# A new order of steps for four engines, and three score products and a value product of the first attention on GpSimd

**Profile.** How to read it: one execution, slowest core, us unless ns; L and a number is a source line. 1 busy time by engine, 2 the same in 40 slices (tenths; PEclk the granted TensorE clock), 3 DMA queues, 4 the chain that set the end, 5 groups by cost and what they waited for, 6 DMA issues and landing times.

```text
span 410.9 us, 8515 instructions; the slowest of 8 cores (401.8 to 410.9 us)
## 1 busy us (share of the span) xinstructions
...
## 2 busy tenths in 40 slices
...
GB/s 174 202 98 0 2 1 2 0 2 287 239 2 2 2 3 0 2 0 0 92 128 108 2 0 2 0 2 2 2 2 1 2 2 2 2 0 4 2 3 13
DMA packets 13999, 14.23 MB, mean 35 GB/s; under 512 B 6619, under 2 KB 11336, under 8 KB 13640
## 3 DMA queue, kind: packets, MB, share of 16 engines
...
...
## 4 chain that ended last, share of the span: by engine, by line
PE 50%; DVE 14%; issue 6%; ACT 6%; SPq 4%; DMA 1%; POOL 1%; ACTq 0%; DVEq 0%; POOLq 0%
PE P L962 7%; PE P L137 4%; SPq L130 4%; PE P L970 4%; PE P L1668 3%; PE P L530 3%; PE P L898 2%; PE P L919 2%; DVE s L1362 2%; PE P L1677 2%; PE P L1060 2%; PE P L1062 2%; PE P L932 2%; PE P L1758 2%; DMA c<-in_L2x_wo 1%
## 5 line engine op out<-in xcount | busy, mean ns | idle before, releaser
L137 PE MATMUL P<-none 128*128 128x512 bf16 x242 | 61.6, 401 | 0.0
L137 PEld LDWEIGHTS P<-none 128*128 128x128 bf16 x242 | 24.5, 103 | 27.1 <-issue 6.4
L1362 DVE TENSOR_REDUCE s<-P 128x4 f32<-128x616 f32 x32 | 24.0, 793 | 12.2 <-PE P L1021 12.0
L962 PE MATMUL P<-s,arena 128*128 128x256 f32 x128 | 28.7, 380 | 0.0
L962 PEld LDWEIGHTS P<-s,arena 128*128 128x128 f32 x128 | 24.2, 190 | 3.4 <-DVE s L1305 0.2
L1270 DVE TENSOR_REDUCE s<-P 128x2 f32<-128x768 f32 (+3 forms) x22 | 23.8, 1117 | 2.4 <-PE P L882 2.3
L1127 ACT ACTIVATE s<-P 128x1024 f32<-128x1024 f32 x20 | 20.1, 1026 | 9.3 <-PE P L898 6.4
L1584 PE MATMUL P<-all_o_wq,pack 128*128 128x128 f32 x2 | 0.8, 486 | 26.8 <-DMA all_o_rhs<-in_L3f_rhs 26.8
L1982 DVE CUSTOM_DVE_ANT_0 P<-P,arena 128x256 f32<-128x256 f32 (+1 forms) x32 | 17.0, 587 | 5.5 <-PE P L1668 5.4
L1847 ACT ACTIVATE s<-P,s 128x256 f32<-128x256 f32 (+1 forms) x32 | 16.7, 585 | 3.5 <-DVE s L1982 2.9
L1668 PE MATMUL P<-early,s 128*128 128x256 bf16 (+1 forms) x96 | 17.4, 326 | 0.6 <-ACT s L1836 0.3
...
## 6 DMA issues: line engine op xcount, KB each, us to landing
arena<-in_L0m_w SPq DMA_DIRECT2D x1, 2048.0 KB, 10.0
...
arena<-in_L0x_outs SPq DMA_DIRECT2D x1, 640.0 KB, 13.4
all_w<-in_L2m_w SPq DMA_DIRECT2D x1, 640.0 KB, 4.9
...
```

The costliest lines, as they stand in the source:

```text
L137: nc.tensor.matmul(G["P"][:, bank, :].rearrange("p (n c) -> p n c", n=4), G["none"][:], G["none"][:].unsqueeze(1).to_broadcast([128, 4, 12 ...
L962: m = mm(P[:, bank, HALF * half:HALF * half + HALF], w1[:, e, half * 512 + h * 128:half * 512 + h * 128 + 128], hm[b][:, e], start=e == 0, ...
L1362: ops.tensor_reduce(nm[b][:, t, 8 * h + 4 * pg:8 * h + 4 * pg + 4].rearrange("p (i e) -> p e i", e=2), P[:, bank:bank + 2, 0:2 * LK].rearr ...
```

**Starting point.**

- median of 3 runs: 411.88 us (409.41 to 412.29)
- profiled execution: 412.69 us; span of its slowest core 410.9 us, of the others 401.8 to 410.6
- busy share of the span: TensorE 84%, VectorE 64%, ScalarE 41%, GpSimd 22%
- 8.0 to 26.7 us: TensorE 0.00 us busy, VectorE 1.24 us, ScalarE and GpSimd 0.00 us; transfers 193 GB/s
- 33.2 to 50.0 us: TensorE 15.72 us busy, VectorE 9.44, ScalarE 6.42, GpSimd 4.02
- 50.0 to 75.0 us: TensorE 23.93 us busy, VectorE 24.33, ScalarE 3.03, GpSimd 0.00
- granted TensorE clock: 1.00 to 200 us, 0.86 from 200 to 250, 0.93 from 250 to 300, 1.00 to 350, 0.94 to the end

**Reference program.**

```python
        kv_c = kv @ w_kv_comp
        qc = q @ w_q_down
        q_nope = (qc @ w_q_up).reshape(b, lq, H, HD)
        q_rope = (qc @ w_q_rope).reshape(b, lq, H, R)
        q_rope = _rope(q_rope, jnp.arange(lq)[None, :, None])
        k_nope = (kv_c @ w_k_up).reshape(b, lk, H, HD)
        k_rope = _rope(kv_c @ w_k_rope, jnp.arange(lk)[None, :])
        v = (kv_c @ w_v_up).reshape(b, lk, H, HD)
        scale = 1.0 / np.sqrt(HD + R).astype(np.float32)
        scores = (jnp.einsum('bqhd,bkhd->bhqk', q_nope, k_nope) + jnp.einsum('bqhr,bkr->bhqk', q_rope, k_rope)) * scale
        k_idx = jnp.arange(lk)[None, None, :]
        q_seg = seg_id[:, :, None]
        good = (k_idx <= q_seg) & (k_idx >= q_seg - LOOKBACK)
        neg = jnp.finfo(scores.dtype).min
        scores = jnp.where(good[:, None, :, :], scores, neg)
        attn = jax.nn.softmax(scores, axis=-1)
        out = jnp.einsum('bhqk,bkhd->bqhd', attn, v).reshape(b, lq, H * HD)
        return out @ w_out
```

**Modification.** The whole list is another permutation of nearly the same steps, with other banks. `pw.o` is no longer the first step of TensorE but comes after the seventh `G.w` step (`G.w.22`). Three score products (02, 12, 32) are `gv` and `pp` instead of `pm`, and the value product of tile 1 is `ap` instead of `av`. The matmuls without use are 242 in both lists, in 28 groups instead of 30. The product of a GpSimd step is written over its own input, `gs`, instead of into a buffer of `prod`. The middle and the tail keep their steps and their engines; their order and banks differ throughout.

```diff
@@ -148,68 +148,68 @@
-STEPS = """pn.w pw.o@0 dm.18.0@1 cx.w@1 xt.w@2 cc.w xc.w cp.w dm.4.1@3 pk.w@3 kf.w nw.w@4 oh.w tb.w.0@1 sw.w tb.w.1@2 te.w.0 rw.w fl.w.0@1 te.w.1 ms.m zq.f.0
-    fl.w.1@2 fe.w.0 rt.w zm.m.0 fe.w.1 qc.w dm.5.2@3 ga.w.0@3 cn.a cn.t cn.m ga.w.1@1 ge.w.0 wf.w@2 ge.w.1 rg.w.0 ga.w.2@1 we.w ga.w.3@2 ge.w.2 gp.m
-    gt.w.0@1 ge.w.3 pw.m@3 kt.w.0 gt.w.1@4 rg.w.1 cw.m G.w.02@6 kt.w.1 G.w.00@2 pm.w.02 ps.w.02 G.w.12@4 pm.w.00 G.w.01@6 pm.w.12 ps.w.00 gt.w.2@1 pre.t@2
-    kt.w.2 pm.w.01 G.w.22@4 pc.t ps.w.12 ps.w.01 G.w.11@2 pm.w.22 G.w.10@6 pm.w.11 ps.w.22 gt.w.3@1 G.w.21@2 kt.w.3 ps.w.11 pm.w.10 G.w.31@4 pm.w.21
-    G.w.30@6 ps.w.10 ps.w.21 G.w.32@2 s1.w.0 g2.t@1 pm.w.31 ew.w.0 gc.t s2.w.0 G.w.20@4 ps.w.31 pm.w.20 av.w.0 ps.w.20 dm.12.3@1 ot.w.0@1 av.w.1 pm.w.30
-    ot.w.1@4 oe.w.0 pm.w.32 ps.w.30 ps.w.32 ow.w.0@1 oe.w.1 s1.w.1 ow.w.1@2 xw.w.0 ew.w.1 xw.w.1 s2.w.1 cen.f.0@3 fs.f.0 av.w.3 var.f.0@1 ro2.f.0 av.w.2
...
-    o.o.0@2 x.o.0 sm.o.1.r va.o.1.b n.q.0@1 sq.q.0 rs.q.0 nr.o.1.r qa.q.0 dm.16.28@2 va.o.1.r tq.q.0@2 on.o.1 cq.q.0 o.o.1@3 pr.q.0@0 x.o.1 yr.q.0 n.q.1@2
-    sq.q.1 rs.q.1 qa.q.1 dm.17.29@3 tq.q.1@3 cq.q.1 pr.q.1@0 yr.q.1""".split()
+STEPS = """pn.w dm.19.0@0 cx.w@0 xt.w@1 cc.w xc.w cp.w dm.4.1@2 pk.w@2 kf.w tb.w.0@0 tb.w.1@1 te.w.0 oh.w nw.w@2 te.w.1 sw.w rt.w dm.5.2@0 fl.w.0@0 zm.m.0 rw.w
+    fl.w.1@1 fe.w.0 ms.m zq.f.0 ga.w.1@4 fe.w.1 qc.w ga.w.0@5 ge.w.1 cn.m cn.t wf.w@4 cn.a ge.w.0 rg.w.0 ga.w.3@5 we.w ga.w.2@4 ge.w.3 gt.w.0@5 ge.w.2
+    gt.w.1@0 kt.w.0 rg.w.1 kt.w.1 G.w.00@2 gp.m G.w.10@0 pm.w.00 ps.w.00 G.w.11@2 pm.w.10 G.w.02@4 pm.w.11 ps.w.10 G.w.01@0 gv.w.02 ps.w.11 pp.w.02
+    gt.w.2@2 pm.w.01 G.w.12@4 kt.w.2 ps.w.01 G.w.22@0 gv.w.12 ps.w.02 pp.w.12 pw.o@2 pw.m@3 pm.w.22 pre.t@4 cw.m ps.w.22 G.w.20@0 pc.t ps.w.12 g2.t@3
+    pm.w.20 gt.w.3@4 gc.t G.w.21@6 kt.w.3 s1.w.0 ps.w.20 ew.w.0 G.w.30@0 s2.w.0 G.w.32@4 pm.w.21 ap.w.1 av.w.0 G.w.31@6 gv.w.32 ps.w.21 ot.w.0@3 pm.w.30
+    pm.w.31 pp.w.32 ps.w.30 ot.w.1@0 oe.w.0 ps.w.31 ps.w.32 s1.w.1 ow.w.0@1 oe.w.1 xw.w.0 ew.w.1 ow.w.1@3 s2.w.1 xw.w.1 av.w.2 dm.2.3@0 cen.f.0@0 fs.f.0
+    var.f.0@1 av.w.3 ot.w.2@3 ro2.f.0 ro.f.0 fz.f.0 yz.f.0 cv.f.0 ot.w.3@1 oe.w.2 p.f.0.0@0 oe.w.3 ow.w.2@3 xr.f.0.0 ow.w.3@1 p.f.0.1@4 xw.w.2 xw.w.3
+    cen.f.1@3 cn.c xr.f.0.1 zm.m.1 fs.f.1 var.f.1@0 zq.f.1 f1.f.0 ro2.f.1 zk.c zk.a ro.f.1 fz.f.1 table.f f2.f.0 fr1.f.0 cv.f.1 fr2.f.0 f5.f.0 dm.20.4@1
+    p.f.1.0@1 yz.f.1 p.f.1.1@0 xr.f.1.0 t1.f.0.0@3 tf.f.0.0@4 xr.f.1.1 c1.f.0.0 tf.f.0.1@5 t1.f.0.1@1 f1.f.1 cf.f.0.0 cf.f.0.1 dm.2.5@0 R.f.0.010@6 f2.f.1
...
+    sm.o.1.r n.q.0@6 sq.q.0 rs.q.0 nr.o.1.r qa.q.0 dm.13.26@0 va.o.1.r tq.q.0@0 on.o.1 cq.q.0 o.o.1@1 pr.q.0@7 x.o.1 yr.q.0 n.q.1@0 sq.q.1 rs.q.1 qa.q.1
+    dm.17.27@1 tq.q.1@1 cq.q.1 pr.q.1@2 yr.q.1""".split()
@@ -408,8 +408,8 @@
     pv, on, wo = [sb(f"pv{t}", [128, 3, H, 32]) for t in range(QT)], sb("on", [128, 4, T]), sb("wo", [128, 4, C])
     pooled = sorted(s[2] for s in S.of("pool") if s[0] == "pp")
     own = sorted(s[2] for s in S.of("dve") if s[0] == "pm")
-    gs, prod = [sb(f"gs{i}", [128, H, R]) for i in range(len(pooled))], [sb(f"prod{i}", [128, H, R]) for i in range(3 + len(pooled))]
-    buffer = lambda n: prod[3 + pooled.index(n)] if n in pooled else prod[own.index(n) % 3]
+    gs, prod = [sb(f"gs{i}", [128, H, R]) for i in range(len(pooled))], [sb(f"prod{i}", [128, H, R]) for i in range(3)]
+    buffer = lambda n: gs[pooled.index(n)] if n in pooled else prod[own.index(n) % 3]
     pair = lambda u: slice(2 * u, 2 * u + 2)
```

More of the change, by code:

```diff
@@ L148, in route_top @@
     link(dve, nc.vector.tensor_tensor(hot, eq, top.unsqueeze(2).to_broadcast(wide), ALU.is_equal), step)
-STEPS = """pn.w pw.o@0 dm.18.0@1 cx.w@1 xt.w@2 cc.w xc.w cp.w dm.4.1@3 pk.w@3 kf.w nw.w@4 oh.w tb.w.0@1 sw.w tb.w.1@2 te.w.0 rw.w fl.w.0@1 te.w.1 ms.m zq.f.0
-    fl.w.1@2 fe.w.0 rt.w zm.m.0 fe.w.1 qc.w dm.5.2@3 ga.w.0@3 cn.a cn.t cn.m ga.w.1@1 ge.w.0 wf.w@2 ge.w.1 rg.w.0 ga.w.2@1 we.w ga.w.3@2 ge.w.2 gp.m
-    gt.w.0@1 ge.w.3 pw.m@3 kt.w.0 gt.w.1@4 rg.w.1 cw.m G.w.02@6 kt.w.1 G.w.00@2 pm.w.02 ps.w.02 G.w.12@4 pm.w.00 G.w.01@6 pm.w.12 ps.w.00 gt.w.2@1 pre.t@2
-    kt.w.2 pm.w.01 G.w.22@4 pc.t ps.w.12 ps.w.01 G.w.11@2 pm.w.22 G.w.10@6 pm.w.11 ps.w.22 gt.w.3@1 G.w.21@2 kt.w.3 ps.w.11 pm.w.10 G.w.31@4 pm.w.21
-    G.w.30@6 ps.w.10 ps.w.21 G.w.32@2 s1.w.0 g2.t@1 pm.w.31 ew.w.0 gc.t s2.w.0 G.w.20@4 ps.w.31 pm.w.20 av.w.0 ps.w.20 dm.12.3@1 ot.w.0@1 av.w.1 pm.w.30
-    ot.w.1@4 oe.w.0 pm.w.32 ps.w.30 ps.w.32 ow.w.0@1 oe.w.1 s1.w.1 ow.w.1@2 xw.w.0 ew.w.1 xw.w.1 s2.w.1 cen.f.0@3 fs.f.0 av.w.3 var.f.0@1 ro2.f.0 av.w.2
[L157 to L195, removed]
-    sc.l.0.1@0 cq.l.0.10 mo.l.0.0 n.l.1@5 sc.l.0.5@1 mo.l.0.1 sq.l.1 sc.l.0.3@2 ex.l.0.0 mo.l.0.5 qn.l.1@6 ex.l.0.1 mo.l.0.3 rs.l.1 tp.l.0.0@0 tp.l.0.1@3
-    ce.l.0.0 sc.l.0.7@4 ex.l.0.3 sc.l.0.2@0 ce.l.0.1 mo.l.0.7 dg.l.1 tp.l.0.3@2 qe.l.1 sc.l.0.4@3 mo.l.0.2 ex.l.0.5 kk.l.1@6 tw.l.1 ce.l.0.3 tp.l.0.5@1
-    ex.l.0.2 rb.l.1@2 ex.l.0.7 tp.l.0.2@0 mo.l.0.4 la.l.1 va.l.0.0@7 ce.l.0.2 kc.l.1 tp.l.0.7@4 ex.l.0.4 va.l.0.1 sc.l.0.6@0 ce.l.0.5 ce.l.0.7 tp.l.0.4@3
-    mo.l.0.6 kp.l.1 ce.l.0.4 l1.l.1 ex.l.0.6 dm.2.12@1 va.l.0.2 l2.l.1 l3.l.1 tp.l.0.6@6 l4.l.1 ce.l.0.6 l5.l.1 dm.3.13@0 tq.l.1.00@0 kh.l.1 tq.l.1.10@1
-    va.l.0.3 tq.l.1.01@6 v.l.0 tq.l.1.11@2 cq.l.1.00 w.l.0 m.l.0 cq.l.1.01 tn.l.0 cq.l.1.11 dm.5.14@3 sc.l.1.0@4 o.l.0@0 cq.l.1.10 mo.l.1.0 sc.l.1.1@2
-    sc.l.1.2@6 mo.l.1.1 ex.l.1.0 mo.l.1.2 ex.l.1.1 dm.4.15@1 tp.l.1.0@4 ce.l.1.0 x.l.0 sc.l.1.3@2 xy.e.0 tp.l.1.1@0 ex.l.1.2 mo.l.1.3 sc.l.1.4@4 ce.l.1.1
-    sc.l.1.5@6 mo.l.1.4 ex.l.1.3 va.l.1.0@0 mo.l.1.5 n.e.0@1 tp.l.1.3@2 sq.e.0 rs.e.0 ex.l.1.5 ce.l.1.3 r1.e.0 tp.l.1.5@6 dg.e.0 tp.l.1.2@2 ce.l.1.5
-    ce.l.1.2 sc.l.1.7@6 rb.e.0@1 e2.e.0 ex.l.1.4 mo.l.1.7 sc.l.1.6@2 va.l.1.1 z.e.0 ex.l.1.7 mo.l.1.6 tp.l.1.4@4 G.e.0.0@1 ce.l.1.4 r2.e.0 tp.l.1.7@6
-    T.e.0.0 va.l.1.2 ex.l.1.6 A.e.0.0 tr.e.0@4 G.e.0.2@5 ch.e.0 ce.l.1.7 G.e.0.1@2 mk.e.0@1 tp.l.1.6@3 T.e.0.1 cme.e.0 A.e.0.1 mu.e.0.0 ce.l.1.6 mu.e.0.1
-    T.e.0.2 dm.4.16@6 va.l.1.3 A.e.0.2 v.l.1 O.e.0@1 w.l.1 m.l.1 x.e.0 n.o.0@0 tn.l.1 o.l.1@1 sq.o.0 rs.o.0 x.l.1 xq.o.0 xy.e.1 dm.7.17@2 n.e.1@2 h1.o.0
-    sq.e.1 sp.o.0 rp1.o.0 rs.e.1 rp2.o.0 s5.o.0 dg.e.1 r1.e.1 dm.9.18@0 t1.o.0@1 rb.e.1@0 c1.o.0 dm.3.19@3 sc.o.0.r@4 sc.o.0.a@6 z.e.1 e2.e.1 sc.o.0.b@2
-    to.o.0.a G.e.1.0@0 G.e.1.2@1 T.e.1.0 A.e.1.0 ex.o.0.a G.e.1.1@6 r2.e.1 T.e.1.1 sm.o.0.a A.e.1.1 dm.7.20@7 tr.e.1@7 ch.e.1 to.o.0.b mk.e.1@0 T.e.1.2
-    cme.e.1 mu.e.1.0 mu.e.1.1 A.e.1.2 ex.o.0.b to.o.0.r dm.12.21@6 O.e.1@6 x.e.1 ex.o.0.r nr.o.0.a dm.4.22@0 n.o.1@0 sq.o.1 rs.o.1 sm.o.0.b dm.4.23@1
-    va.o.0.a@1 xq.o.1 h1.o.1 rp1.o.1 sp.o.1 rp2.o.1 s5.o.1 nr.o.0.b dm.10.24@2 t1.o.1@2 c1.o.1 dm.4.25@0 sc.o.1.a@4 sm.o.0.r sc.o.1.b@2 to.o.1.a va.o.0.b
-    sc.o.1.r@6 to.o.1.r ex.o.1.a sm.o.1.a to.o.1.b ex.o.1.r nr.o.1.a ex.o.1.b nr.o.0.r sm.o.1.b dm.35.26@0 va.o.1.a@0 dm.4.27@2 va.o.0.r nr.o.1.b on.o.0
-    o.o.0@2 x.o.0 sm.o.1.r va.o.1.b n.q.0@1 sq.q.0 rs.q.0 nr.o.1.r qa.q.0 dm.16.28@2 va.o.1.r tq.q.0@2 on.o.1 cq.q.0 o.o.1@3 pr.q.0@0 x.o.1 yr.q.0 n.q.1@2
-    sq.q.1 rs.q.1 qa.q.1 dm.17.29@3 tq.q.1@3 cq.q.1 pr.q.1@0 yr.q.1""".split()
```

51 lines of the change are left out of this document (added).

**Effect.** Change in run time: -5.8%.

The changed kernel takes 387.18 us in the median of 4 runs (385.51 to 390.19), the kernel before 412.09 beside it. The ratio is 0.9424, with a 95% interval of 0.9338 to 0.9511: 24.9 us less. Medians and ranges here are of all runs of a kernel; a ratio leaves out the few slow ones. The profiled execution's slowest core spans 386.1 us (378.0 to 386.1 over the cores), where it was 410.9.

What follows compares the result with a forecast made beforehand. The prediction took the kernel's start to be held by TensorE's first product, pw.o, waiting for weights, with all compute engines idle for 27 us. Sum: 411.9 - 23 - 3.5 = 385.4; predicted 385.5 us, range 379.5 to 392.

Steps and rivals of the forecast that it cites:

- The main cause: Head of TensorE's order: pw.o waits for the third attention's weights until 26.79 us, though nothing of it is needed early.
- The start: Kernel's beginning: with pw.o moved back, VectorE's first reduction starts near 10.0 instead of 33.82 us; 23 us counted.
- no wait for the transfers of the first attention: Window stage: its largest transfer is there at 18.4 us, its product runs at about 21, so no wait counted.
- Three score products and one value product on GpSimd: Window stage, about 51 to 77 us: 4.6 us leave VectorE, TensorE's feeding and later joins take some back; 3.5 us counted.
- The new order of all later stages: First convolution attention to the end: same work newly permuted, counted as zero, with four microseconds either way.

**Why the prediction was right, and where its reasons were short.**

The prediction was 385.5 us with a range of 379.5 to 392; measured were 387.18. The main cause is the one it named. In the old order TensorE's first step was a product that needs the last of the first batch of transfers, so the engine began at 26.79 us, and all work that needs its results with it. With nothing but a wait for these same transfers put back at the head of the changed kernel, it took 412.18 us (one run), beside 412.39 of the kernel before: without the removal of this wait nothing of the gain is left.

- **The start, 23 us forecast.** The first reduction of the context came 24.1 us earlier in the mean of the eight cores (33.3 to 9.2), and the first score product 24.9. The forecast counted no wait for the transfers of the first attention (the window stage), and its largest one, issued at 4.95 us, took 13.9, while its product ran at 22.44 us. VectorE's first steps do wait for a small one, the segment indices, until 7.0 to 9.2 us, which is why the reduction starts at 8.4 to 10.5 us. The forecast had about 10. The mechanism and the size were right.
- **What the forecast did not see: the start needs more than the move.** The forecast took it that the later steps would follow the reduction at their old distance. With the product alone moved, in the old order, the kernel took 394.29 us, 18.1 less than before. VectorE's first small steps had been done over 20 us before TensorE's first transposes; now its reduction started 3.08 us after the first of these and not 0.42 (core 0). In its old order the small steps of a norm stood ahead of the rope product that TensorE's gather waits for, so TensorE paused 0.53 to 2.03 us, and on five of eight cores its granted clock then fell to the lower level (0.50, 1.2 GHz) until 33 to 35 us. The changed order has the rope product first. With the move and this one exchange, and no other part of the change, the kernel took 387.39 us, the whole gain. With the old order on VectorE and the pause filled with nine more idle matmuls, the clock stayed at 1.00 on all cores from 12 to 32 us as well, and the kernel took 390.44 us (one run).
- **Three score products and one value product on GpSimd, 3.5 us forecast.** From the first score product to the last update of X by the window stage took 37.5 us in the mean, and 38.8 with these products back on VectorE: 1.3 us, and 1.7 (36.7 against 38.4) on the cores whose clock stayed at 1.00 there. This term was sized too large, at twice what was measured: the forecast took 4.6 us of work away and let the two engines run side by side at their own lengths. The value product left on VectorE took 3.68 us instead of 1.75 while GpSimd worked on its own. So the 1.75 us saved by moving one value product were outweighed by 1.93 on the other. TensorE waited for that longer product, 1.98 us on every core, and on four of them its clock was then at 0.50 for about 3.4 us, which made the stretch 38.2 to 38.3 us there. With this one product returned to VectorE and the score products left on GpSimd, the wait was 0.05 us at most and the stretch 36.9 us on seven cores: the score products are worth 1.5 us, the value product 0.2 at best. The Trainium skill, page "SBUF — State Buffer", section "Who interferes with whom", says that a VectorE instruction with two SBUF inputs contends with a GpSimd instruction that reads SBUF, and one with at most one SBUF input outside the 2-port modes does not. The trace agrees in both halves: 3.68 us for the product with two inputs in SBUF, and an unchanged 0.96 for the score product that reads PSUM and SBUF. The same section of the Trainium skill calls the shared ports an exclusive lock; the lengths here agree, since VectorE's product ended 1.62 us after GpSimd's (48.05 and 46.43), about its own 1.75.
- **The new order of all later stages, zero forecast.** From the last update of X to the end the mean was 317.8 us before and 318.2 after. That term held, within the four microseconds allowed to it. Hundreds of steps changed place to no gain: in one profiled execution each, the four kernels with the old order took 316.5 to 317.8 us for this part in the mean of the cores, the four with the new one 318 to 319.5. Why the new order is the longer one, by about 1.6 us, is open.

The sum was 26.5 us, and 24.9 were measured (25.9 in the mean of the cores): the start gave 1.1 us more than counted, the way from there to the first score product 0.8, the rest of the window stage, GpSimd's work included, 1.4 instead of 3.5, and the later stages took back 0.4. So the small error of the sum is partly luck: a start larger than counted stands against a GpSimd term half as large. What also remains open is the difference of some microseconds between the slowest cores of such kernels in the last 250 us, where the granted clocks of the cores differ (mean clock 0.955 to 0.973 over the cores of the changed kernel); no run here separated it.
